# Four places for normalised rows in the second attention, and another order of scores, mixing, counts and rows

## The diff under test

There are four places for normalised rows, used in turn, so that a row is overwritten four turns later and not two. TensorE does the first half of the scores, the first half of the mixing, the second half of the scores, the second half of the mixing. In all steps before the last ones the counts of a group stand right behind the mixing, ahead of the turns and the output products, and VectorE makes the group's row numbers ahead of the norms and the addition. Two tiles, `sent` and `part_t`, have moved in SBUF, and their first writes wait for the zero fills, for which only the first scatter waited.

```diff
+    PLACES = 4
...
-        xn = sb("xn", [P, 2, D])
+        xn = sb("xn", [P, PLACES, D])
...
+        sent = sb("sent", [P, SENT, 2, D], BF16)
+        part_t = sb("part_t", [P, 2, P])
         parts_p = sb("parts_p", [P, 2, 2, HALF, P], BF16)
...
-        part_t = sb("part_t", [P, 2, P])
         row_t = sb("row_t", [P, KD, 2, P])
-        sent = sb("sent", [P, SENT, 2, D], BF16)
...
                 place(("mix", step - 2, m))
+            if step in rows_at and step < TAIL:
+                place(("counts", rows_at[step]), by_act=False)
             for t in turns(step):
                 place(("turn", t))
...
-            if step in rows_at and step < TAIL:
-                place(("counts", rows_at[step]), by_act=False)
...
+                if t == 0:
+                    pool.wait_ge(w["cleared"], 16 * (FILLS + 1))
...
-                nc.gpsimd.tensor_copy(row_of(t)[:, 0, :], xn[:, n % 2, :]).then_inc(sent_high, 1)
+                nc.gpsimd.tensor_copy(row_of(t)[:, 0, :], xn[:, n % PLACES, :]).then_inc(sent_high, 1)
...
-                    if g == 0:
-                        pool.wait_ge(w["cleared"], 16 * (FILLS + 1))
...
             for step in range(STEPS):
-                if step < NT:
-                    for half in range(2):
+                for half in range(2):
+                    if step < NT:
                         score_half(step, half)
-                if 2 <= step < NT + 2:
-                    for m in range(2):
-                        mix(step - 2, m)
+                    if 2 <= step < NT + 2:
+                        mix(step - 2, half)
+                if step in rows_at and step < TAIL:
+                    counts(rows_at[step])
                 for t in turns(step):
                     turn(("turn", t))
...
-                if step in rows_at and step < TAIL:
-                    counts(rows_at[step])
...
-                if n >= 2:
-                    past = at_turn[n - 2]
+                if n >= PLACES:
+                    past = at_turn[n - PLACES]
                     act.wait_ge(unit_ready, unit[past] + 1)
                     if past[0] == "route":
                         act.wait_ge(sent_made, past[1] + 1)
...
             def part_copy(t):
                 u = unit["part", t]
                 act.wait_ge(unit_ready, u + 1)
+                if t == 0:
+                    act.wait_ge(w["cleared"], 16 * (FILLS + 1))
...
+                if step in rows_at and step < TAIL:
+                    rows_of(rows_at[step])
                 if step in norms_at and step < TAIL:
                     norms(norms_at[step])
                 if 3 <= step < NT + 3:
                     add(step - 3)
                     if step + 1 in norms_at:
                         moments(norms_at[step + 1])
-                if step in rows_at:
+                if step in rows_at and step >= TAIL:
                     rows_of(rows_at[step])
```

More of the change, by code:

```diff
@@ L879, in split @@
                     pool.wait_ge(scores_ready, 2 * NT)
-                nc.gpsimd.tensor_copy(row_of(t)[:, 0, :], xn[:, n % 2, :]).then_inc(sent_high, 1)
+                nc.gpsimd.tensor_copy(row_of(t)[:, 0, :], xn[:, n % PLACES, :]).then_inc(sent_high, 1)
                 pool.wait_ge(sent_high, t + 1)
-                nc.gpsimd.tensor_tensor(row_of(t)[:, 1, :], xn[:, n % 2, :], row_of(t)[:, 0, :], ALU.subtract
+                nc.gpsimd.tensor_tensor(row_of(t)[:, 1, :], xn[:, n % PLACES, :], row_of(t)[:, 0, :], ALU.subtract
                                         ).then_inc(sent_made, 1)
@@ L943, in turn @@
                 for k in range(KD):
-                    last = nc.tensor.transpose(bank(u)[:, k * P:(k + 1) * P], xn[:, n % 2, k * P:(k + 1) * P],
+                    last = nc.tensor.transpose(bank(u)[:, k * P:(k + 1) * P], xn[:, n % PLACES, k * P:(k + 1) * P],
                                                core.ident[:, :])
@@ L1086, in norm @@
                     act.wait_ge(norms_made, groups_of[t] + 1)
-                nc.scalar.activation(xn[:, n % 2, :], core.x[:, t, :], ACT.Identity, bias=core.shift[:, t:t + 1],
+                nc.scalar.activation(xn[:, n % PLACES, :], core.x[:, t, :], ACT.Identity, bias=core.shift[:, t:t + 1],
                                      scale=core.rstd[:, t:t + 1]).then_inc(xn_made, 1)
```

## The computation

```python
def _layernorm(x, axis=-1, eps=1e-05):
    m = jnp.mean(x, axis=axis, keepdims=True)
    v = jnp.var(x, axis=axis, keepdims=True)
    return (x - m) / jnp.sqrt(v + eps)
...
    def _L1_xattn_ref(input_Q, input_K, input_V, Wq, bq, Wk, bk, Wv, bv, Wo):
        B, S, D, H, DK = (4, 1024, 512, 16, 64)
        ...
        scores = jnp.einsum('bhqd,bhkd->bhqk', Q, K) / np.sqrt(DK).astype(np.float32)
        attn = jax.nn.softmax(scores, axis=-1)
        context = jnp.einsum('bhqk,bhkd->bhqd', attn, V)
        context = context.transpose(0, 2, 1, 3).reshape(input_Q.shape[0], -1, H * DK)
        return jnp.einsum('bse,de->bsd', context, Wo)
...
            router_logits = jnp.einsum('td,de->te', x_flat, moe_router)
            topk_logits, topk_idx = jax.lax.top_k(router_logits, TOP_K)
            ...
            x_sort = x_flat[token_ids_sort]
            ...
            w13_out = jax.lax.ragged_dot(x_sort, moe_w13, group_sizes)
...
    x = x + _L0_xattn_ref(ctx_1024, ctx_1024, _layernorm(x, axis=-1), ...)
    x = x + _L0_ffn_ref(_layernorm(x, axis=-1), ...)
    x = x + _L1_xattn_ref(_layernorm(x, axis=-1), ctx_1024, ctx_1024, ...)
    x = x + _L1_ffn_ref(_layernorm(x, axis=-1), ...)
    return x
```

## The kernel as it stood

| | |
|---|---|
| median of 3 runs | 2727.38 us |
| the profiled execution: its time, its span | 2727.42 us, 2725.4 us |
| TensorE, VectorE, GpSimd, ScalarE busy over the span | 85%, 57%, 44%, 38% |
| second attention, 946 to 1557 us | 611 us, TensorE busy 498.5 us |
| one repeat of four steps, 1295 to 1365 us | 70 us: TensorE 61.16, VectorE 49.29, GpSimd 33.89, ScalarE 33.55 us busy, mean granted clock 0.93 |
| its end, 1480 to 1557 us | 77 us: TensorE busy 36.64 us, mean granted clock 0.64 |

### One profiled run, no edit

How to read it: one execution, slowest core, us unless ns; L and a number is a source line. 1 busy time by engine, 2 the same in 40 slices (tenths; PEclk the granted TensorE clock), 3 DMA queues, 4 the chain that set the end, 5 groups by cost and what they waited for, 6 DMA issues and landing times.

```text
span 2725.4 us, 43663 instructions
## 1 busy us (share of the span) xinstructions
PE 2305.8 (85%) x14790; PEld 1167.5 (43%) x14791; DVE 1541.5 (57%) x2416; ACT 1027.4 (38%) x1628; POOL 1203.0 (44%) x1011
## 2 busy tenths in 40 slices
PE   8799984666676589888887599999999999999990
PEld 5466652232232245444444244444444444444440
DVE  4599978888888557777678642232223322332226
ACT  2355657878888444444445211111111111111110
POOL 0344432768778522444456780060435602461205
PEclk9799996889889789999998699999999999999995
DMA  6400004334445834444446373363445533554527
GB/s 240 147 2 2 2 32 159 128 127 155 178 174 186 295 50 87 81 96 101 95 99 151 135 185 70 65 149 78 119 119 149 147 82 88 143 139 108 138 62 274
DMA packets 475065, 329.57 MB, mean 121 GB/s; under 512 B 382362, under 2 KB 385434, under 8 KB 474426
## 3 DMA queue, kind: packets, MB, share of 16 engines
q1 hardware_dynamic: 451898, 248.15, 34.0%
q0 software_dynamic: 23040, 79.72, 9.2%
HBM read 101.77 MB, written 136.64 MB: 87 GB/s over the span
## 4 chain that ended last, share of the span: by engine, by line
PE 52%; DVE 6%; POOL 3%; issue 2%; ACT 1%; DMA 1%; POOLq 0%; SPq 0%; ACTq 0%; DVEq 0%
PE e_gate_up L2198 27%; PE e_out L2211 14%; PE a_out L1034 5%; PE a_ring L988 4%; PE a_ring L1022 1%; PE a_ring L944 1%; DVE weights L1240 1%; POOL a_parts_p L903 1%; DVE weights L1232 1%; DVE a_top L1247 1%; DVE a_total L1260 0%; DMA e_mid<-sorted_y,plan_y_rows 0%; PE a_scores L1005 0%; POOL a_sent L882 0%; POOL sorted_x L888 0%
## 5 line engine op out<-in xcount | busy, mean ns | idle before, releaser
L2198 PE MATMUL e_gate_up<-weights,keys 128*128 x3408 | 749.6, 380 | 12.9 <-DMA keys<-sorted_x 12.9
L2262 DVE TENSOR_TENSOR e_mid<-e_gate,e_gate_up 128x512 f32<-128x512 f32 x142 | 97.6, 687 | 760.4 <-ACT e_gate L2237 760.4
L2198 PEld LDWEIGHTS e_gate_up<-weights,keys 128*128 128x128 bf16 x3408 | 334.1, 98 | 416.7 <-issue 16.3
L2211 PE MATMUL e_out<-weights,e_mid_t 128*128 x1704 | 379.4, 379 | 1.0 <-ACT e_y_rows L2245 0.9
L2237 ACT ACTIVATE e_gate<-e_gate_up 128x512 f32<-128x512 f32 x142 | 84.8, 597 | 640.5 <-PE e_gate_up L2198 640.5
L2211 PEld LDWEIGHTS e_out<-weights,e_mid_t 128*128 128x128 bf16 x1704 | 166.7, 98 | 202.4 <-issue 2.2
L1653 PE MATMUL f_out<-f_w,hidden 128*128 128x512 f16 x512 | 143.7, 407 | 100.6 <-ACT hidden L1772 100.6
L2096 POOL TENSOR_TENSOR e_token<-e_token 1x1 f32<-1x1 f32 x6 | 1.1, 183 | 505.2 <-PE e_out L2211 505.2
L1573 POOL TENSOR_TENSOR hidden<-hidden,f_up_row 128x512 f32<-128x512 f32 x128 | 186.1, 1465 | 78.3 <-ACT f_up_row L1804 78.3
L1584 POOL TENSOR_TENSOR f_shared<-f_shared 128x512 f32<-128x512 f32 x128 | 186.6, 1461 | 75.7 <-DVE f_shared L1885 75.7
L2103 POOL TENSOR_TENSOR weights<-raw_weights,weights 128x1024 bf16<-128x1024 f32 x88 | 189.6, 2154 | 7.4
(11 more groups left out here) (297 smaller groups left out, 3783.5 us busy)
## 6 DMA issues: line engine op xcount, KB each, us to landing
sorted_x<-f_zero_row SPq DMA_DIRECT2D x8, 8448.0 KB, 24.0
raw_weights<-in_w POOLq DMA_DIRECT2D x88, 512.0 KB, 4.2
sorted_y<-f_zero_row SPq DMA_DIRECT2D x1, 18176.0 KB, 72.1
sorted_y<-e_y_rows SPq DMA_DIRECT2D x71, 256.0 KB, 2.2
x<-in_x SPq DMA_DIRECT2D x4, 2048.0 KB, 21.4
out<-x SPq DMA_DIRECT2D x32, 256.0 KB, 5.1
hidden<-in_w_t SPq DMA_DIRECT2D x1, 4096.0 KB, 17.7
f_shared<-in_w_t SPq DMA_DIRECT2D x1, 4096.0 KB, 13.5
```

Source lines behind the costliest of these rows:

```text
L2198: last = nc.tensor.matmul(gate_up[half][:, part, :], x_t[:, u, a, k, :], plan.weights13[:, bass.ds(expert % 2, 1), b, k, col:col + 512], s ...
L2211: last = nc.tensor.matmul(out[:, :], mid_t[:, u, j // (MC // 2), a, j % (MC // 2), :], plan.weights2[:, bass.ds(expert % 2, 1), b, j, :], ...
L2262: nc.vector.tensor_tensor(mid[:, half, :], gate[:, half, :], gate_up[half][:, 1, :], ALU.mult).then_inc(mid_made, 1)
```

## Timing with the edit

Run time went down by 1.4%.

The changed kernel takes 2686.43 us, the median of 5 runs (2683.62 to 2698.39), against 2728.84 us before (5 runs, 2725.86 to 2730.34): a ratio of 0.9856, 95% interval 0.9842 to 0.9871. Run again beside another kernel it took 2687.67 us (4 runs, 2685.20 to 2695.52), ratio 0.9838 (0.9817 to 0.9859). Both profiled executions of the changed kernel are the slowest of their series (2698.39 and 2695.52 us, where the others lie from 2683.62 to 2687.86 us), so their traces are read stage by stage and not by their end.

The account below looks back on a forecast made before the run. The prediction took TensorE to bound the kernel, in the second attention and the experts. It summed 22 + 6 + 10 + 4 = 42 us, less 4 us of new waits: 2727.4 - 38 = 2689 us, between 2670 and 2710.

Parts of the forecast that it names:

- TensorE's wait for normalised rows: In the second attention, TensorE's wait for rows from ScalarE, 26.3 us over the stage; about 22 us expected back.
- The wait for a PSUM bank behind it: TensorE's wait for a bank that late ScalarE has not copied out, 12.7 us over the stage; half expected back.
- Products at the faster rate: The 24 products behind the hole were to run faster: 1.1 to 2.4 us a repeat, some 10 us.
- The first mixing between the score halves: Was to hide most of the 7.2 us in which the second half waits for the last query chunk, about 4 us.
- Earlier counts: Counts and rows made earlier only feed GpSimd's scatter, said to be off the path; nothing was put on them.
- its way to the slower side: Counts before output products, rows before additions, zero fills: waits in eight groups eat the gain, about 2735 us; slower 0.03.
- New short waits for ScalarE's normalising and the router's small products: A few of the microseconds won were to come back as such waits on TensorE, say 4 us.
- The first split and the wait for the zero fills: Part of the slower case: the first split now waits for the zero fills; no size of its own.

## Review

### Why the prediction was right

**The main cause.** Nearly all of the gain is one wait. ScalarE overwrote a normalised row only after GpSimd had split the old one, and stood still 3.9 us for it in every repeat of four steps of the second attention; TensorE, which bounds the kernel there, stood still 4.3 us behind it (the hole) and then ran slowly. Four places take that wait away. With the whole change a repeat went from about 70 to 62 us, the five repeats from 347.9 to 310.8 us, the kernel from 2728.8 to 2686.4 us. Put back alone, with the four places and all the rest of the change in place, the wait makes the kernel take 2721.8 us and the five repeats 344.8 us. The places alone, in the kernel before, bring it to 2694.7 us; all of the change but the places brings 2722.1 us. (The kernel before took 2729.0 us beside the first of these runs and 2726.6 us beside the other two.)

**Point by point.** The predicted time was 2689 us (2670 to 2710), the measured one 2686.4 us, and the hole was the reason that the prediction gave. The closeness is in part luck: its 42 us less 4 us for new waits stand against 37.1 us in the five repeats and 42.4 us between the medians, and in between a term that was too large, a cost that was left out and new waits that did not come in the repeats cancel. The terms of its sum, against what the five repeats showed:

- TensorE's wait for normalised rows, 22 us expected: right. It fell from 4.28 to 0.16 us in a repeat, 20.6 us in five, and from 26.3 to 0.4 us over the stage. The prediction took about six repeats with the hole; there are five, and some 4 us of the rest lay behind step 28, where losing them brought nothing: that stretch grew from 116.7 to 117.8 us.
- The wait for a PSUM bank behind it, 6 us expected: too much. It went from 1.97 to 1.35 us in a repeat, about 3 us in five, since the bank still waits for ScalarE's copy and VectorE's subtraction.
- Products at the faster rate, 10 us expected: about the right size. The output products behind the hole took 6.42 to 7.56 us in the kernel before, by its chain of waits, against 5.29 us elsewhere, 8.0 us in all in the five repeats; in the changed kernel one of five still took longer, 6.25 us against 5.13. The prediction left out the transposes, which also ran slowly behind the hole: 1.11 and 1.09 us against 0.66 and 0.63, about 4.5 us in five repeats.
- The first mixing between the score halves, 4 us expected: about right. The second half's wait for the last query chunk fell from 7.2 to 1.7 us over the stage. With the old order of scores and mixing the five repeats take 314.6 us, 3.7 us more, of which about 1.6 us are one more repeat with slow products.
- Earlier counts, nothing expected: wrong in the last stretch of the stage. There the counts wait up to 8.0 us for VectorE's choice with the output products behind them; with the counts and row numbers back in their old places that stretch takes 111.5 us and not 117.8, while the five repeats stay at 311.0 us. This is read from the traces, two of the changed kernel and one without the early counts; the times of the two kernels are too close to prove it. It holds only beside the new order, in which score halves and mixing halves alternate: with scores and mixing in the old order the early counts made that stretch 113.9 us in place of 115.4. The prediction named this as its way to the slower side, microseconds in each of eight groups; such waits came only in the three groups at the end. There no query products stand between the router's products and the counts of a group; that this is the reason is argued, not tried.
- New short waits for ScalarE's normalising and the router's small products, 4 us expected: not in the repeats, where the first is 0.16 us; over the stage the wait of the router's small products for ScalarE's copy fell from 9.4 to 4.0 us. The new waits are those of the counts behind step 28.
- The first split and the wait for the zero fills: no such wait shows in the trace.

What clock the hole cost is seen in the granted clock. In one repeat before, it is 1.00 until TensorE falls idle at 1310.7 us, 0.50 (1.2 GHz) from 1315.0, where TensorE works again, to 1323.5 us, and 1.00 (2.4 GHz) again from 1326.7 us; its mean is 0.93 to 0.95 in each of the last four repeats before, and 1.00 in three of them and 0.97 in the other after. The hole is not the only way to such a fall: in the repeat of the changed kernel with 6.25 us the granted clock was 0.51 from 1291 to 1294 us, behind a wait of 1.35 us that four other repeats passed at full clock. With the hole the output products ran slowly in all five repeats of three kernels, without it in one to three of five.

On the fall of the clock the Trainium skill agrees: its page "TensorE: Matmul & The Clock Gate", section "HAM oscillation — how this bites in real kernels", says that waits between groups of products can take the engine back to the half rate, so that the next group starts slowly. The trace agrees: behind the waits of 4.28 and 1.97 us, with the granted clock at 0.50 at first, the 24 output products took 7.74 us; behind 0.16 and 1.35 us, at 1.00, they took 5.13 us (23 of the 24 are recorded).

### What to carry to other kernels

When the bounding engine waits for a producer, ask what the producer waits for: here it was not its input but a third engine, still reading the old contents of the place that it was to fill. When a slow reader shares a buffer's places with a fast one, more places can take the slow one off the path: four did so here, three were not tried. The test is cheap, since putting back only the wait, and not the sharing, tells whether it was that. And look at a short product that waits for a long chain and stands ahead of work that is ready, above all at the end of a stage where nothing else fills the time: here such counts cost 6.3 us in one order of the other products and nothing in another, so it has to be tried in the order that is kept.

### What the runs showed that was not expected

The experts' stage, which the change doesn't touch, took 1107.5 us in the trace before, 1106.9 and 1107.0 us with two places and with the wait put back, and 1113.0 and 1115.7 us in the two traces of the changed kernel. These 5 to 8 us may be a good part of what the two traced executions lie above their medians; no other execution of the changed kernel was traced, so this isn't shown. TensorE's waits in that stage, changed kernel, 1523 to 2636 us ("issue" is a wait for nothing that the profile shows):

```profile
PE e_out L2215 <- issue: 2.6, 1, 2.6
PE e_out L2215 <- DMA e_mid_t<-e_mid_parts: 1.6, 1, 1.6
PE e_out L2215 <- ACT e_y_rows L2249: 1.0, 1, 1.0
```

Before, only the last of the three was there, with 0.9 us. A transposed tile that landed late by DMA is one part, 1.6 us; what delayed it stays open and wasn't tried, and so does the wait of 2.6 us. With the places alone the stage also took 1113.9 us, with the counts put back 1108.3 us, without alternating scores and mixing 1108.7 us, so of the 13.7 us by which the kernel with four places and alternating scores and mixing (2681.0 us) beats the one with places alone (2694.7 us) about 5.5 us lie there in their traces, and 9.4 us in the five repeats and the stretch behind them.
